# A recommendation tower on one core: the first top layer of the previous tile moved behind the second pair of class 0 fills

**Trace summary.** How to read it: one execution, slowest core, us unless ns; L and a number is a source line. 1 busy time by engine, 2 the same in 40 slices (tenths; PEclk the granted TensorE clock), 3 DMA queues, 4 the chain that set the end, 5 groups by cost and what they waited for, 6 DMA issues and landing times.

```text
span 241.6 us, 9269 instructions
## 1 busy us (share of the span) xinstructions
PE 223.0 (92%) x4107; PEld 199.5 (83%) x4107; DVE 158.3 (66%) x438; ACT 126.1 (52%) x236; POOL 154.1 (64%) x162
## 2 busy tenths in 40 slices
PE   0699989877897999999999999999999999999995
PEld 0266548777697788999999999999999999999994
DVE  6979699999938999993792099059319707911001
ACT  0277765458655503662674376258439626735221
POOL 5777777787777777777777777777777774000000
PEclk9999999999999999999999999999999999999999
DMA  6960463223460341312130213213122221210200
GB/s 129 341 211 15 107 201 90 70 53 61 96 174 16 69 115 25 74 20 58 21 81 14 64 26 69 54 24 78 32 47 46 46 61 18 62 38 15 61 4 1
DMA packets 15043, 16.80 MB, mean 70 GB/s; under 512 B 4977, under 2 KB 12866, under 8 KB 15003
## 3 DMA queue, kind: packets, MB, share of 16 engines
q1 hardware_dynamic: 10043, 13.66, 20.8%
q0 software_dynamic: 4960, 2.55, 7.2%
HBM read 10.51 MB, written 0.00 MB: 44 GB/s over the span
## 4 chain that ended last, share of the span: by engine, by line
PE 63%; POOL 21%; issue 7%; DMA 5%; ACT 2%; DVE 0%; SPq 0%; POOLq 0%
POOL rows L525 21%; PE banks L927 19%; PE banks L918 13%; PE banks L910 12%; PE banks L966 4%; PE banks L992 4%; PE banks L958 3%; PE banks L959 3%; DMA sums<-sums 2%; DMA rows<-in_tbl,idx 2%; PE banks L948 1%; ACT sums L1165 1%; PE banks L1105 1%; PE banks L1003 1%; DMA idx<-in_ids 1%
## 5 line engine op out<-in xcount | busy, mean ns | idle before, releaser
L525 POOL DMA_INDIRECT rows<-in_tbl,idx x155 | 152.5, 984 | 48.0 <-issue 46.3
L1165 ACT ACTIVATE sums<-banks 75x504 f32<-75x504 f32 (+2 forms) x72 | 49.8, 702 | 39.5 <-PE banks L918 24.8
L927 PE MATMUL banks<-sums,wr_mem 115*128 115x128 f32 (+3 forms) x496 | 60.4, 278 | 0.2
L927 PEld LDWEIGHTS banks<-sums,wr_mem 115*128 115x128 f32 (+3 forms) x496 | 57.2, 192 | 1.3 <-issue 0.3
L1137 ACT ACTIVATE blocks<-feats 32x640 f32<-32x640 f32 (+1 forms) x64 | 36.3, 568 | 12.8 <-DVE banks L626 12.0
L743 DVE TENSOR_TENSOR h_sb<-banks,h_dense 128x512 f32<-128x512 f32 x7 | 4.8, 689 | 52.8 <-PE banks L959 52.8
L910 PE MATMUL banks<-blocks,pairs 128*75 128x72 f32 x512 | 36.1, 230 | 2.5 <-ACT blocks L1137 2.5
L918 PE MATMUL banks<-blocks,pairs 64*59 64x54 f32 (+1 forms) x2048 | 36.8, 219 | 1.7 <-issue 1.2
L910 PEld LDWEIGHTS banks<-blocks,pairs 128*75 128x75 f32 x512 | 35.4, 148 | 3.5 <-issue 2.0
L918 PEld LDWEIGHTS banks<-blocks,pairs 64*59 64x59 f32 (+1 forms) x2048 | 33.6, 132 | 5.0 <-issue 2.5
L643 DVE TENSOR_TENSOR pairs<-banks,feats 128x512 f32<-128x512 f32 (+3 forms) x32 | 33.8, 1056 | 0.0
(11 more groups left out here) (81 smaller groups left out, 219.5 us busy)
## 6 DMA issues: line engine op xcount, KB each, us to landing
rows<-in_tbl,idx POOLq DMA_INDIRECT x155, 4.1
sums<-sums SPq DMA_DIRECT2D x8, 216.0 KB
hot_tables<-in_tbl SPq DMA_DIRECT2D x8, 125.0 KB
sums<-sums SPq DMA_DIRECT2D x8, 120.0 KB
wr_mem<-in_w_t SPq DMA_DIRECT2D x1, 896.0 KB, 8.3
wr_mem<-in_w_t SPq DMA_DIRECT2D x1, 768.0 KB, 6.2
hot_idx<-in_hot_ids SPq DMA_DIRECT2D x2, 384.0 KB, 5.6
sums<-sums SPq DMA_DIRECT2D x8, 90.0 KB
```

Source lines behind the costliest of these rows:

```text
L525: pool.indirect_dma_start(rows[t % 2][:, f * K:(f + 1) * K], None, tables[f], bass.IndirectOffsetOnAxis(ap=idx[t % 2][:, f:f + 1], axis=0) ...
L927: last = pe.matmul(z_ps[:, 1, :], wr[0:n, unit, :], sums[0:n, unit, :], start=(start and unit == units[0]), stop=(unit == Z2_LAST[-1]))
L1165: act.activation(sums[0:ROWS[c], UNIT0[c]:UNIT0[c] + COLS[c], :].rearrange("w c (h n) -> w h c n", h=HALVES)[:, :, :, r0 * QH:(r0 + n) * Q ...
```

**Starting point.**

| what | value |
|---|---|
| time, median of 3 runs | 242.6 us (241.69 to 242.78) |
| profiled execution, its own time | 243.41 us |
| its span in the profile | 241.6 us |
| TensorE busy | 223.0 us (92% of the span) |
| VectorE busy | 158.3 us (66%) |
| GpSimd busy | 154.1 us (64%) |
| ScalarE busy | 126.1 us (52%) |
| TensorE clock granted, mean | 1.0 of full speed |

**Reference program.**

```python
e = jnp.stack([tbl_f[ids[:, f]] for f in range(26)], axis=1)      # 1024 x 26 x 32
x1 = jnp.einsum('bik,bjk,hij->bhk', e, e, W1) + b1                # 128 maps
x2 = jnp.einsum('bik,bjk,hij->bhk', x1, e, W2) + b2               # 128 maps
z = jnp.sum(jnp.concatenate([x1, x2], axis=1), axis=-1)           # 1024 x 256
h = jnp.concatenate([z, dense_ctx], axis=1)                       # 1024 x 272
h = jnp.maximum(h @ W_top1 + b_top1, 0.0)                         # 1024 x 512
h = jnp.maximum(h @ W_top2 + b_top2, 0.0)                         # 1024 x 256
y = h @ W_top3                                                    # 1024 x 1
```

**Modification.** From tile 2 on `hidden1` of tile t - 1 is called behind the fourth fill of class 0 of tile t, where before it stood between the second and the third. The four fills of class 0, 256 products, so follow each other, and `z2_packed` comes right after `hidden1`. Tile 1 (`first`) keeps its order, and the lists of VectorE and ScalarE stay as they are.

```diff
                 if first:
 
                     hot(3)
-                hidden1(g, t - 1, first)
                 if first:
+                    hidden1(g, t - 1, first)
 
                     hot(4)
                 sums_fill(g, t, P2_FILLS + 2)
                 sums_fill(g, t, P2_FILLS + 3)
                 if first:
                     pe.wait_ge(hot_kept, 5)
+                else:
+                    hidden1(g, t - 1)
                 z2_packed(g, t)
 
                 hidden2(g, t - 1)
```

**Outcome.** The kernel now needs 5.9% more time.

With the change the kernel took 256.6 us (median of 4 runs, 255.95 to 257.23) against 242.14 us before (median of 4 runs): a ratio of 1.0589, 95% interval 1.0555 to 1.0623. It became slower by about 14.5 us, almost twice what was forecast. The span in the profile grew from 241.6 to 255.4 us. TensorE was busy for 224.6 us (223.0 before), so most of what came in is idle time. The granted clock was full in both.

What follows compares the result with a forecast made beforehand. It took VectorE's and ScalarE's chain from the first layer's end to bound the kernel: 7.2 us in tiles 3 to 6, 0.2 in tile 2, 0.6 in tile 7, 8.0 us in all; 250.2 us predicted, range 248.0 to 251.8.

Steps and rivals of the forecast that it cites:

- tile 2: First tile changed: the 1.86 us of L1003 fill the gap, so only about 0.2 us is lost.
- the late layer: Ahead of L910: VectorE's and ScalarE's chain still takes about 8.1 us, TensorE has 6.1 us of work, idles some 2 us per tile.
- the size of the burst: Class 0 fills: 2.1 us of third and fourth fills move ahead of the layer; no lengthening was counted.
- two switches between the array's shapes: Around the first top layer on TensorE: two switches go, saving at most 0.3 us together.
- A slip in the adding: In the total: a sum of 8.0 us was said to give 250.4 us, trimmed to 250.2 us.
- The relu's wait: Ahead of the second top layer: some 0.3 us vanishes in idle time; in tile 7 the later relu delays that layer.
- tiles 3 to 6: Where a next tile follows: a net loss of about 1.8 us per tile, 7.2 us in four.
- tile 7 and the end: Last tile: the later relu delays the second layer and last drain, about 0.6 us, an estimate.

**Why the forecast of slower was right and its size too small.**

The forecast was 250.2 us, 8 us more than before; the kernel took 256.6 us against 242.14 us. From tile 2 on, where the change acts, it lost 13.3 us and not 8.0.

**The main cause is the late layer, and that step held.** With the first top layer behind all four fills of class 0, VectorE and ScalarE start their chain for the next tile later, and TensorE idles until it ends. The forecast said that the next tile's class 1 fills (L910) start about 8.1 us behind the end of the first layer, since VectorE's dense add waits for the layer, VectorE makes the next tile's features only behind it, and ScalarE's copies into `blocks` need those. After the change that was 7.99 us in tile 5, and TensorE waited four times for about 1.4 us ahead of L910. With TensorE's order left as before and only the dense add delayed by three more adds, the same wait came (5.5 us in all) and the kernel took 250.96 us. With the layer late but the features ahead of the dense add, and the relu behind the fourth drain, it went, and the kernel took 250.75 us. From the start of tile 2's first fill to the start of the last group of products the kernel before took 133.98 us, the changed one 13.3 us more, and the one with only the dense add delayed 9.5 us more: lateness makes up the larger part.

**The step that failed is the size of the burst.** The forecast took the 256 products of class 0 to run at the speed of the two halves and even subtracted up to 0.3 us per tile for two switches between the array's shapes that go. What showed of these is 0.09 us: the layer took 1.89 us from start to start in five of six tiles, before 1.98. (Of the 0.32 us that the forecast read as one switch, 0.22 us are the spacing of the layer's pairs themselves.) The burst grew, from a mean of 4.58 to 5.17 us, 3.55 us over six tiles. With the layer ahead of a whole burst, and so not late, the fills still took 31.07 us in all, against 27.49 us before; with the layer late and the 10 slower products of `z2_packed` between the two halves they took 27.09 us. A slip in the adding changes little: 8.0 us on the 242.6 us on record before make 250.6 us and not 250.4.

**What lengthens the burst most visibly are gaps in which TensorE waits for instructions.** The timeline shows 2.6 us of such gaps in four bursts, 0.37 to 0.84 us each, against 0.2 us in all before. They stand at fixed places of TensorE's stream: with 64 products and their loads, 128 instructions, added at the kernel's start they came 64 products sooner, exactly as counted, in five of six tiles, and with the layer's 16 products moved ahead of the burst they came 16 products sooner, in one tile 17. In tiles 3 and 6 no gap lies in the burst, and there the fills took no longer than before (4.64 and 4.27 us against 4.67 and 4.78). The queue of the instructions carried 0.52 MB in 32 packets, 16 KB each. A fetch that began at 184.78 us in tile 5 was followed by the gap's end at 187.41, 2.6 us later, while 128 products with their loads, one block, take about 2.1 us in a burst. The Trainium skill ("Runtime: NRT & Kernel Launch", section "Instruction fetch mechanics") says that an engine's instructions come in blocks of 16 KiB, 256 instructions, and that crossing into the next is mostly hidden. On the size this trace agrees (0.52 MB in 32 packets); on the hiding it does not where a whole block lies in a burst, with gaps of 0.37 to 0.84 us. Before, the layer's 16 slow products (1.98 us) stood in the middle of the burst; a block with them lasts some 3.8 us, an estimate from 112 of the fast products and these 16, longer than the fetch of 2.6 us.

**The relu's wait was sized right where the forecast hid it, and missed at the ends.** In tiles 3 to 6 the second layer's wait for the relu (0.33 us) lies inside the chain of 8 us and adds nothing, as was said. In tiles 2 and 7 no such idle time covers it: with the second layer's own restart it is 0.5 us in each. There the burst's growth (1.52 and 1.12 us) and, in tile 7, a wait of 0.5 us for `sums` at the end come on top: tile 2 lost 1.9 us and tile 7 and the end 2.0 us, where 0.2 and 0.6 us were forecast. Tiles 3 to 6 lost 2.33 us each on average, where 1.8 were.

**What stays open** is what else the burst's growth holds. The four bursts with gaps grew by 4.1 us, the gaps in them are 2.6 us. With two pairs of banks the third fill must wait for the first one's drain, and the profile puts 0.2 us of TensorE's waits down to it in one tile; the burst without those waits was not tried. The rest shows as products that follow each other more slowly, and no run shows why.

**What to carry to other kernels.**

Before work is moved ahead of a product that others wait for, follow what starts at that product's end on every engine up to the next place where the busy engine needs it; here 8 us of VectorE and ScalarE ran unseen beside an engine that never idled, and of the 2.1 us of fills taken out of their shadow about 2.0 us per tile came back as time lost. A long run of small products is not just the sum of its parts: find the gaps put down to "issue" in the runs that exist and ask what longer ones do, and keep slower work between such runs. When an added piece of work is to shift something, count in a trace how many instructions it becomes.

**What the runs showed of the hardware that was not expected.**

- TensorE can outrun the supply of its own instructions: 128 products with their loads pass in about 2.1 us, and gaps of 0.37 to 0.84 us followed in bursts of 256 (up to 1.28 us with half a block added, 1.34 us once with the layer ahead of the burst), at fixed places of the stream.
- A float32 matmul call leaves two matmuls and two weight loads in the stream: 64 calls more were 128 more of each (4107 to 4235).
- Products of a single column against 128x128 weights were no cheap filler: at the kernel's start 128 such matmuls took 27.47 us, 0.21 us each, where those of the first layer, with 128 columns, started 0.22 us apart in pairs, 0.11 us each. Each wrote the column that the one before had written; whether that is why was not tried.
